# Row sums, shift diagonal and rotated halves of a latent attention moved between engines

## The edit

GpSimd adds the diagonal tiles to the running sum too, so one total per unit remains, in four buffers instead of two. For both heads of a chunk together, TensorE multiplies the two totals by a block of 64 columns of ones, ScalarE copies the result out, TensorE turns it with four transposes, and VectorE takes the reciprocals. The diagonal of the shift is made by ScalarE in four tiles instead of by VectorE in one operation. ScalarE exchanges the rotated halves while it evicts the query from PSUM, so VectorE multiplies by the sine once instead of twice. The ring holds 14 steps instead of 15, and the scheduler's estimates follow.

```diff
 PER_PAIR = 2 * NCH
-HELD_STEPS = 15
+HELD_STEPS = 14
 SECOND_PASS_AFTER = 12.0
 QUERY_SLOTS = 3
...
         k, due, last = NCH * p + j, FIRST_STEP[u] - 6.0, FIRST_STEP[u + 1] - 1
-        add("tensor", 1.3, due, ("query", u), ("split_low", p), of("low", u - 2))
-        add("scalar", 0.55, due, ("query_out", u), ("query", u))
-        add("vector", 1.2, due, ("sine", u), ("query_out", u), of("whole", u - 1))
+        add("tensor", 1.3, due, ("query", u), ("split_low", p), of("low", u - 2), of("whole", u - 1))
+        add("scalar", 1.5, due, ("query_out", u), ("query", u))
+        add("vector", 0.9, due, ("sine", u), ("query_out", u))
         add("pool", 1.3, due, ("cosine", u), ("query_out", u), of("whole", u - 1))
...
         add("tensor", 0.5, urgent, ("turn_max", u), ("max", last), of("spread", u - 1))
-        add("vector", 1.4, urgent, ("turn_max_out", u), ("turn_max", u), of("spread", u - 1))
-        add("tensor", 0.35, urgent, ("spread", u), ("turn_max_out", u), of("add", FIRST_STEP[u] - 1))
+        add("vector", 0.7, urgent, ("turn_max_out", u), ("turn_max", u))
+        add("scalar", 1.2, urgent, ("diag", u), ("turn_max_out", u), of("spread", u - 1))
+        add("tensor", 0.35, urgent, ("spread", u), ("diag", u), of("add", FIRST_STEP[u] - 1))
         add("scalar", 0.55, urgent, ("drain", u), ("values", last), of("fold", u - 1))
         add("vector", 0.65, urgent, ("fold", u), ("drain", u), of("spread_inverse_out", k - 1))
-        add("tensor", 1.3 + (0.5 if j else 0.0), urgent, ("sums", u), ("exp", last), ("sum", FIRST_STEP[u] + 2 * j - 1) if j else None, of("widen", k - 1))
-        add("vector", 0.2, urgent, ("sums_out", u), ("sums", u), of("widen", k - 1))
         if h:
-            add("scalar", 0.4, urgent, ("widen", k), ("sums_out", u - 1), ("sums_out", u), of("spread_inverse", k - 1))
+            add("tensor", 1.1, urgent, ("sums", k), ("sum", FIRST_STEP[u] - 1), ("sum", last))
+            add("scalar", 0.55, urgent, ("sums_out", k), ("sums", k), of("turn_sums", k - 1))
+            add("tensor", 0.5, urgent, ("turn_sums", k), ("sums_out", k), of("widen", k - 1))
+            add("vector", 0.2, urgent, ("turn_sums_out", k), ("turn_sums", k))
+            add("scalar", 0.6, urgent, ("widen", k), ("turn_sums_out", k), of("spread_inverse", k - 1))
             add("tensor", 0.6, urgent, ("spread_inverse", k), ("widen", k), ("fold", u))
...
         add("tensor", 0.1 + 3 * total / 2250, g, ("scores", g), ("low", u), of("scores", g - 1), of("evac", g - 2), of("max", g - 2))
-        full = s < 2 * j
-        if held < 0:
-            summed = None
-        elif LATENT_STEPS[held][1] < 2 * LATENT_UNITS[LATENT_STEPS[held][0]][1]:
-            summed = ("sum", held)
-        else:
-            summed = ("sums", LATENT_STEPS[held][0])
-        add("scalar", on_scalar, g, ("evac", g), ("scores", g), of("values", held), summed)
+        add("scalar", on_scalar, g, ("evac", g), ("scores", g), of("values", held), of("sum", held))
         add("vector", 0.0 if j and s == 0 else elementwise + (0.6 if j and s == 2 * j + 1 else 0.0), g + 1.0, ("max", g), ("evac", g),
...
             of("fold", u - 1) if s == 0 else None)
...
-        if full:
-            add("pool", sum_parts(g) * 1.3, late, ("sum", g), ("exp", g), ("sum", g - 1) if s else None, of("sums", u - 2) if s == 0 else None)
+        add("pool", (1.3 if sum_parts(g) == 1 else sum(0.15 + w / 420 for w in widths) if len(widths) > 1 else 2.6), late, ("sum", g), ("exp", g), of("sum", g - 1),
+            of("sums", u // 2 - 2) if s == 0 else None)
...
                     elif kind == "sums":
-                        _, j, _ = LATENT_UNITS[n]
-                        end = FIRST_STEP[n + 1]
-                        pe.wait_ge(s["exp_done"], PARTS_DONE[end - 1])
-                        if j:
-                            pe.wait_ge(s["tiles_summed"], SUMS_DONE[end - 1])
+                        pe.wait_ge(s["tiles_summed"], SUMS_DONE[FIRST_STEP[2 * n + 2] - 1])
+                        for h in range(2):
+                            last = nc.tensor.matmul(bank[KL * h:KL * h + KL, :], core.ones[:, 0:KL], summed[:, (2 * n + h) % 4, :], start=True, stop=True)
+                        last.then_inc(s["side_done"], 1)
+                    elif kind == "turn_sums":
+                        pe.wait_ge(freed(("sums", n)), use["sums", n] // 2 + 1)
                         for i in range(TPC):
-                            cols = slice(i * P, (i + 1) * P)
-                            if j:
-                                nc.tensor.matmul(bank[:, i:i + 1], summed[:, n % 2, cols], core.ones[:, 0:1], start=True, stop=False)
-                            for d in range(i + 1):
-                                last = nc.tensor.matmul(bank[:, i:i + 1], slot(end - 2 + d // 2)[:, d % 2, cols], core.ones[:, 0:1],
-                                                        start=(j == 0 and d == 0), stop=(d == i))
+                            last = nc.tensor.transpose(bank[:, i * P:(i + 1) * P], sums_t[:, i * P:(i + 1) * P], core.ident)
                         last.then_inc(s["side_done"], 1)
...
                             act.wait_ge(s["values_done"], n - HELD_STEPS + 1)
-                            u, step = LATENT_STEPS[n - HELD_STEPS]
-                            if step < 2 * LATENT_UNITS[u][1]:
-                                act.wait_ge(s["tiles_summed"], SUMS_DONE[n - HELD_STEPS])
-                            else:
-                                wait_side(act, ("sums", u))
+                            act.wait_ge(s["tiles_summed"], SUMS_DONE[n - HELD_STEPS])
...
+                    elif kind == "diag":
+                        act.wait_ge(freed(("turn_max", n)), use["turn_max", n] // 2 + 1)
+                        if n:
+                            act.wait_ge(s["spread_done"], n)
+                        for i in range(TPC):
+                            nc.scalar.activation(shift_diag[:, i], minus_ident[:], ACT.Copy, scale=row_max[:, n % 2, i:i + 1]).then_inc(s["diag_ready"], 1)
+                    elif kind == "sums_out":
+                        wait_side(act, ("sums", n))
+                        if n:
+                            wait_side(act, ("turn_sums", n - 1))
+                        nc.scalar.activation(sums_t[:], side(("sums", n))[:], ACT.Copy).then_inc(freed(("sums", n)), 1)
...
                             act.wait_ge(s["query_lo_done"], n - 1)
-                        nc.scalar.activation(query[:, n % 2], side(("query", n))[:], ACT.Copy).then_inc(freed(("query", n)), 1)
+                        if n:
+                            act.wait_ge(s["query_whole"], n)
+                        whole = side(("query", n))
+                        nc.scalar.activation(turn_b[64:96], whole[96:P], ACT.Copy).then_inc(s["halves_swapped"], 1)
+                        nc.scalar.activation(turn_b[96:P], whole[64:96], ACT.Copy).then_inc(s["halves_swapped"], 1)
+                        nc.scalar.activation(query[:, n % 2], whole[:], ACT.Copy).then_inc(freed(("query", n)), 1)
...
-                        if step == 0:
+                        if step == 0 and u >= 4:
+                            wait_side(pool, ("sums", u // 2 - 2))
+                        if step == 0 and j:
                             nc.gpsimd.tensor_tensor(total, slot(n)[:, 0, :], slot(n)[:, 1, :], ALU.add).then_inc(s["tiles_summed"], 1)
...
                         for i in range(2):
-                            pool.wait_ge(s["tiles_summed"], before + i)
-                            nc.gpsimd.tensor_tensor(total, total, slot(n)[:, i, :], ALU.add).then_inc(s["tiles_summed"], 1)
+                            q0 = queries_from(2 * step + i, j)
+                            so_far = total[:, q0:CH]
+                            if step == 0 and i == 0:
+                                so_far = zero[:].broadcast_to([P, CH])
+                            else:
+                                pool.wait_ge(s["tiles_summed"], before + i)
+                            nc.gpsimd.tensor_tensor(total[:, q0:CH], so_far, slot(n)[:, i, q0:CH], ALU.add).then_inc(s["tiles_summed"], 1)
...
                         wait_side(dve, ("turn_max", n))
-                        nc.vector.reduce_max(row_max[:], side(("turn_max", n))[:].rearrange("p (t k) -> p t k", t=TPC), AX.X)\
+                        if n >= 2:
+                            dve.wait_ge(s["diag_ready"], TPC * (n - 1))
+                        nc.vector.reduce_max(row_max[:, n % 2], side(("turn_max", n))[:].rearrange("p (t k) -> p t k", t=TPC), AX.X)\
                           .then_inc(freed(("turn_max", n)), 1)
-                        dve.wait_ge(freed(("turn_max", n)), use["turn_max", n] // 2 + 1)
-                        if n:
-                            dve.wait_ge(s["spread_done"], n)
-                        nc.vector.tensor_tensor(shift_diag[:], minus_ident[:].unsqueeze(1).broadcast_to([P, TPC, P]),
```

(50 more changed lines are left out.)

## The program it belongs to

```python
q = (_rmsnorm(x @ w_q_a, q_a_ln) @ w_q_b).reshape(b, s, 16, 192)      # 128 plain + 64 rotated
ckv = x @ w_kv_a                                                       # 64 latent + 64 rotated
kv = (_rmsnorm(c_kv, kv_a_ln) @ w_kv_b).reshape(b, s, 16, 256)         # 128 keys + 128 values
rot = concatenate([-x[..., d // 2:], x[..., :d // 2]], axis=-1)
rotated = x * cos + rot * sin                                          # for q_pe and k_pe
scores = einsum('bqhd,bkhd->bhqk', qf, kf) * scale                     # causal mask, s = 2048
o = einsum('bhqk,bkhd->bqhd', softmax(scores), v)
out = o.reshape(b, s, 16 * 128) @ w_out
```

## Baseline

| | |
|---|---|
| time, median of 3 runs (lowest, highest) | 2220.66 us (2203.05, 2222.22) |
| profiled execution | 2205.07 us, span 2203.3 us |
| granted TensorE clock, mean | 0.883 |
| busy over the span: TensorE, VectorE, ScalarE, GpSimd | 2000.7, 1660.8, 1114.9, 792.0 us |
| ScalarE L1100 waiting for scores (L993) | 318.7 us |
| GpSimd L1182 waiting for exponentials (L1105) | 111.7 us |

### Its profile

One profiled execution on the slowest core, in us unless ns is written; L12 is line 12 of the kernel. 1 busy time (PEld: TensorE's weight loads), 2 busy tenths in 40 slices (PEclk: granted clock), 3 DMA queues, 4 the chain that ended last, 5 costly groups with the idle time before them and its releaser, 6 DMA issues. The chain is left out here.

```text
span 2203.3 us, 30217 instructions
## 1 busy us (share of the span) xinstructions
PE 2000.7 (91%) x10904; PEld 1238.1 (56%) x10904; DVE 1660.8 (75%) x2525; ACT 1114.9 (51%) x2075; POOL 792.0 (36%) x636
## 2 busy tenths in 40 slices
PE   4769999999999999999999999957497899999996
PEld 3646656657657657566666666636454444444436
DVE  6758887786887796787786887756856788888725
ACT  1235664564564564564564555521032457777771
POOL 0015564563664572573573663430231100000010
PEclk8878998998898998898998898967798779999998
DMA  2200000000000000000000000010233020020001
GB/s 89 69 21 1 1 1 13 1 1 6 8 1 6 9 1 13 1 1 14 1 1 5 1 1 1 1 41 1 71 68 70 2 30 1 1 30 2 2 1 39
DMA packets 26707, 34.53 MB, mean 16 GB/s; under 512 B 5312, under 2 KB 19648, under 8 KB 26432
## 3 DMA queue, kind: packets, MB, share of 16 engines
q1 hardware_dynamic: 25360, 31.28, 6.0%
q10 hardware_dynamic: 1200, 1.31, 0.2%
HBM read 26.03 MB, written 6.29 MB: 15 GB/s over the span
## 5 line engine op out<-in xcount | busy, mean ns | idle before, releaser
L1100 ACT ACTIVATE lath_held<-lath_score 128x512 f32<-128x512 f32 (+1 forms) x448 | 293.5, 686 | 321.3 <-PE lath_score L993 318.7
L1182 POOL TENSOR_TENSOR lath_summed<-lath_summed,lath_held 128x512 f32<-128x512 f32 x288 | 387.5, 1345 | 130.3 <-ACT lath_held L1105 111.7
L1251 DVE TENSOR_TENSOR lath_held<-lath_held,lath_shift 128x512 f32<-128x512 f32 (+1 forms) x448 | 339.5, 792 | 50.5 <-PE lath_shift L1016 49.2
L1895 ACT ACTIVATE atth_probs<-atth_score 128x512 f32<-128x512 f32 (+3 forms) x640 | 293.2, 541 | 153.4 <-PE atth_score L1814 151.1
L1105 ACT ACTIVATE lath_held<-lath_held 128x512 f32<-128x512 f32 (+1 forms) x448 | 306.8, 719 | 116.9 <-DVE lath_held L1251 115.2
L1004 PE MATMUL lath_out<-lath_held,lat_latent 128*64 128x512 f32 (+3 forms) x1280 | 342.3, 599 | 2.4 <-ACT lath_held L1105 2.4
L1854 DVE TENSOR_REDUCE atth_maxima<-atth_slot 128x2 f32<-128x1024 f32 (+3 forms) x288 | 286.0, 1042 | 54.3 <-PE atth_slot L1797 53.3
L989 PE MATMUL lath_score<-lath_query_hi,lat_key_hi 128*128 128x512 f32 (+3 forms) x640 | 281.4, 440 | 10.2 <-DVE lath_largest L1205 7.1
L993 PE MATMUL lath_score<-lath_query_hi,lat_key_lo 128*128 128x512 f32 (+3 forms) x640 | 271.8, 425 | 0.0
L1205 DVE TENSOR_TENSOR lath_largest<-lath_score,lath_largest 128x256 f32<-128x256 f32 (+3 forms) x336 | 222.2, 685 | 62.0 <-ACT lath_held L1100 58.6
L990 PE MATMUL lath_score<-lath_query_lo,lat_key_hi 128*128 128x512 f32 (+3 forms) x640 | 252.4, 394 | 0.0
(11 more groups left out here) (342 smaller groups left out, 3098.4 us busy)
## 6 DMA issues: line engine op xcount, KB each, us to landing
att_first_query<-att_scratch SPq DMA_DIRECT2D x12, 256.0 KB, 9.0
atth_query<-att_scratch SPq DMA_DIRECT2D x12, 256.0 KB, 8.9
ffn_a_w<-in_L_ffn_W SPq DMA_DIRECT2D x2, 1024.0 KB
lat_raw_out<-in_L_attn_w_out SPq DMA_DIRECT2D x8, 256.0 KB, 2.7
lat_rope<-in_c_rope_feature SPq DMA_DIRECT2D x1, 2048.0 KB, 11.0
ffn_b_w<-in_L_ffn_W SPq DMA_DIRECT2D x2, 1024.0 KB, 7.1
mix_a_factors<-in_L_ffn_factors SPq DMA_DIRECT2D x8, 256.0 KB, 4.0
att_scratch<-attp_high SPq DMA_DIRECT2D x4, 512.0 KB, 2.9
```

Of the source, the lines that this page charges most:

```text
L1100: nc.scalar.activation(slot(n)[:, tiles, q0:CH], score_bank[n % 2][:, tiles, q0:CH], ACT.Copy)\
L1182: nc.gpsimd.tensor_tensor(total, total, slot(n)[:, i, :], ALU.add).then_inc(s["tiles_summed"], 1)
L1251: nc.vector.tensor_tensor(slot(n)[:, tiles, q0:CH], slot(n)[:, tiles, q0:CH], shift[:, q0:CH].unsqueeze(1).broadcast_to([P, count, CH - q0 ...
L1895: nc.scalar.activation(probs[:, step % PROB_STEPS, h, q0:CH], score_bank[u % 3][:, q0:CH], ACT.Exp, scale=SCALE1)\
```

## Forecast, written ahead of the run

TensorE was taken to bound the loop over heads: 155 us of its work and 100 us of slow clock go, some 255 us, of which 190 us count as gained. Predicted 2035 us, 80% between 1975 and 2125 us.

## On the chip

Run time went down by 8.9%.

The kernel with the change takes 2022.55 us (median of 4 runs, 2012.11 to 2024.59) against 2220.65 us before: a ratio of 0.9109, 95% interval 0.9059 to 0.9159, some 198 us less. The profiled executions have spans of 2022.9 and 2203.3 us. The last addition of the loop over heads starts at 1278.4 us instead of 1470.8 us, so the loop gives 192 us (before, it ended near 1471 us and not near 1530 us); what follows lasts 744 us instead of 732 us. That tail is the same program in every kernel here and lasted 731 to 751 us in the profiled executions, so differences of this size between two single executions say nothing.

A forecast was written before the change was run, and what follows sets the result against it.

The forecast's parts named there:

- TensorE is the bound before: First attention's loop over heads: TensorE bounds it, busy 173.85 us of a 175 us stretch, VectorE 138.08.
- Removed work: TensorE in the loop: one-column row-sum matmuls of about 205 us go, 48 us come in, so 155 us go.
- The clock: TensorE in the loop: slow clock behind each one-column block goes, 1.6 us 64 times, another 100 us.
- The loss to waiting: Loop over heads: four engines in fixed order wait more for each other, 190 us of 255 gained, 65 us lost.
- The loads of the others: Other engines in the loop: GpSimd 220 us more, ScalarE about 150 us more, VectorE 134 us less.
- The way to a slower kernel: Loop: late GpSimd holds tiles and next query, ScalarE's evictions wait, TensorE's clock falls; about 2260 us, slower by over 1% 0.04.

## Looking back

### Why the prediction was right in its time, and where its terms missed

The forecast was 2035 us (1975 to 2125); 2022.55 us was measured, a ratio of 0.9109 to before (0.9059 to 0.9159). The forecast was a sum: 155 us of TensorE's work gone, 100 us of slow clock gone, 65 us of that lost to waiting, so 190 us gained. The loop's account reads 132 to 142 us, 87 to 97 us and 39 us, again 190 us. The mechanism was right; that the sum agrees so closely is in part luck, since TensorE's busy time fell by 26 us less than forecast (229 us instead of 255 us) and the loss to waiting was 26 us smaller.

**The main cause** is that TensorE lost its one-column matmuls of the row sums, and with them the slow clock behind each block. With the row sums alone changed (the ring of held steps at 14 with them), the kernel took 2046.72 us where before took 2210.91 us, 164 us less (ratio 0.9243). With only the two moves to ScalarE, it took 2212.16 us, no change (ratio 1.0001, 0.9964 to 1.0039). The two together gave 198 us.

**TensorE is the bound before: right.** In the loop before it was busy for 1277 of 1310 us. Taking 144 us off VectorE in that state gained nothing.

**Removed work, forecast as 155 us: 132 to 142 us, somewhat less.** Busy time of TensorE in the loop fell by 229 us, the clock's part included. I took 3.4 and 2.6 us for an old block, 205 us in all. 28 one-column instructions, the content of a full block, took 3.29 us at full clock, which gives 196 us for all 1664. The wide matmuls and transposes that came in took 58.5 us busy on their two lines, and 54 us counted at full clock, against the forecast 48 us.

**The clock, forecast as 100 us: right in kind, 87 to 97 us.** The mean granted clock of the loop rose from 0.90 to 0.97; length times what the clock lacks of 1.00 gives 131 us before and 34 us after, 97 us less, and 229 us of busy time less 142 us of counted work gives 87 us. The first working comes out somewhat high (for the two blocks below it gives 110 us, where TensorE's busy time differs by 96 us). That such blocks bring the clock down was shown apart. A block of one-column matmuls and a block of wide ones, each keeping TensorE busy for 223 us in all, were put into the new kernel at the same place: 2263.09 us with the narrow block, 2179.87 us with the wide one (one run each), 83 us apart. The 512-column matmuls behind the narrow block took 0.63 us in a stretch with a mean clock of 0.55, behind the wide block 0.39 us at 1.00. 1.00 is the level of 2.4 GHz, and at a mean of 0.55 nearly the whole stretch ran at that of 1.2 GHz. Ahead of the fall TensorE had streamed one column per weight load for 3.29 us and had not been idle. The Trainium skill, "TensorE: Matmul & The Clock Gate", section "What's actually happening", says that the engine is throttled by default and that activity releases it, at the same two speeds. The trace agrees on the two levels: 512-column matmuls start 0.43 us apart behind the narrow block and 0.23 us apart behind the wide one. The trace adds that back-to-back one-column matmuls, with the engine 100% busy in the profile, did not hold the fast one.

**The loss to waiting, forecast as 65 us of 255: right in kind, too large.** TensorE's idle time in the loop rose by 39 us (33 to 72). It was not mainly GpSimd that caused it: with 97 us of GpSimd's work taken away the ratio was 0.9073 against 0.9109, inside the intervals, and the idle time was 65 us. VectorE's running maxima show more clearly: TensorE waited 7.1 us for them before, 45.6 us with the row sums alone changed, at a VectorE 90% busy, and 15.9 us with the moves as well. With only the exchange of halves undone it waited 37.9 us, and the kernel took 2035.29 us. So the moves were worth nothing on the old kernel and 24 to 30 us on the new one (by medians and by ratios), where VectorE had become the next in line. I had them in the account as load only and had not said that their worth depends on the row sums having left TensorE.

**The loads of the others: right.** GpSimd's groups in the loop add up to 935.5 us against 717.2 us, 218 us more (220 forecast), ScalarE was busy 154 us more (150 forecast) and VectorE 127 us less (134 forecast).

**The way to a slower kernel did not come.** GpSimd, late with the diagonals, was to hold the held tiles and so ScalarE's evictions, at about 2260 us. It was 85% busy in a stretch of 154 us, but ScalarE's evictions waited for its sums only 6.4 us in all.

### What to carry to other kernels

Count a matmul of one moving column at what its weight load takes, and look at the granted clock in the row behind a run of them: in the added blocks 28 such instructions took 3.29 us, 0.12 us each, with the weight loads busy for the whole stretch (3.10 of 3.10 us). Here some 196 us of such work also cost 87 to 97 us of slow clock. Summing on an engine with room and reducing over partitions once, with a wide moving operand, took both away. Relief of an engine that is not the bound was worth nothing here (ratio 1.0001) until the bound had moved, and 24 to 30 us after; time such a move after the main step, not only before.

### What the runs showed of the hardware

The clock falls in two kinds of places in these traces. One is behind the stream of one-column matmuls above. The other is behind a real pause: in the kernel after, TensorE was idle for 2.28 us before 597.6 us, and from there to 603.0 us the mean clock was 0.68; it was idle again for 2.30 us before 612.1 us, and from there to 617.0 us the mean was 0.65. The wide 64-column-weight matmuls of the sums, at 605.56 us, ran in a window at 1.00, and the clock stayed at 1.00 behind them until that second pause. No run varied the pauses alone.

Some of VectorE's operations with two SBUF inputs slowed as GpSimd grew busier, those with one input in PSUM did not. The diagonal product of the shift took 865 ns in the kernel before and 1099 ns with the row sums alone changed, where GpSimd was busy for 972 of 1145 us instead of 712 of 1310 us; the second sine product went from 1232 to 1460 ns. But the first sine product took 1115 and then 1092 ns, and the 128x512 maximum of two SBUF tiles 1088 and then 899 ns. The addition of the shift from PSUM took 792 ns and 790 ns. VectorE's busy time in the loop was 1029 us in the one and 1028 us in the other, so the new sums did not lengthen its work as a whole, and this is not why the moves off it paid. First two of these lines of the kernel before, then the four of the kernel with the sums alone:

```profile
L1260 DVE TENSOR_TENSOR lath_turn_b<-lath_query,lat_rope 32x512 f32<-32x512 f32 x64 | 71.4, 1115 | 10.4 <-ACT lath_query L1124 7.0 <-POOL lath_query L1192 1.5
L1205 DVE TENSOR_TENSOR lath_largest<-lath_largest 128x512 f32<-128x512 f32 x48 | 52.2, 1088 | 1.7
```

```profile
L1239 DVE TENSOR_TENSOR lath_shift_diag<-lath_minus_ident,lath_row_max 128x512 fp32r<-128x512 f32 x64 | 70.4, 1099 | 2.2
L1258 DVE TENSOR_TENSOR lath_turn_b<-lath_query,lat_rope 32x512 f32<-32x512 f32 x64 | 93.4, 1460 | 2.0
L1257 DVE TENSOR_TENSOR lath_turn_b<-lath_query,lat_rope 32x512 f32<-32x512 f32 x64 | 69.9, 1092 | 15.4 <-ACT lath_query L1115 7.1 <-POOL lath_query L1188 6.6
L1201 DVE TENSOR_TENSOR lath_largest<-lath_largest 128x512 f32<-128x512 f32 x48 | 43.2, 899 | 1.7
```

The Trainium skill, "GPSIMD Engine Reference", section "1. Specifications", says that GpSimd shares its SBUF interfaces with VectorE and that VectorE instructions with two SBUF inputs contend for them; the two longer durations fit that, while the other two with two SBUF inputs show that a busier GpSimd need not lengthen such an operation.
